# One row of PSUM banks for scores and for all other steps, in the first layer of a two-layer transformer kernel

### What does this kernel compute?

```python
def _L0_attn_ref(x, wq, wk_down, wv_down, wk_up, wv_up, wo):
    q = (x @ wq).reshape(Bq, Tq, N_KV, N_REP, HEAD_DIM)
    k_lat = (x @ wk_down).reshape(Bq, Tq, N_KV, D_LAT)
    v_lat = (x @ wv_down).reshape(Bq, Tq, N_KV, D_LAT)
    k = jnp.einsum('bkhl,ld->bkhd', k_lat, wk_up)
    v = jnp.einsum('bkhl,ld->bkhd', v_lat, wv_up)
    scores = jnp.einsum('bqhrd,bkhd->bhrqk', q, k) * scale
    scores = jnp.where(causal, scores, jnp.finfo(scores.dtype).min)
    probs = jax.nn.softmax(scores, axis=-1)
    y = jnp.einsum('bhrqk,bkhd->bqhrd', probs, v)
    return y.reshape(Bq, Tq, N_HEADS * HEAD_DIM) @ wo
...
def _L0_ffn_ref(x, w_gate, w_up, w_down):
    gate = fp4_linear(x, w_gate)
    y = fp4_linear(x, w_up)
    return fp4_linear(jax.nn.silu(gate) * y, w_down)
...
x = _layernorm(x + _L0_attn_ref(...))
x = _layernorm(x + _L0_ffn_ref(...))
x = _layernorm(x + _L1_attn_ref(...))
x = _layernorm(x + _L1_ffn_ref(...))
```

### What was edited?

The row of banks is chosen at each layer's first score and starts anew there: six banks (6, 7, 0, 1, 2, 3) for layer 0 and for the stretch that follows it, seven as before for layer 1. Until the first score, the steps go round banks 0 to 3 as before. The order of the steps, what each engine does and the sizes stay as they are; only the bank of a step in layer 0 and the release that it waits for are others.

```diff
--- before.py
+++ after.py
@@ -172,8 +172,8 @@
 
         ps = ctx.enter_context(nc.psum_tensor("ps", [P, 8, QC], f32))
         OUT_BANKS = (4, 5)
-        SIDE_BANKS, SCORE_BANKS = (0, 1, 2, 3), (6, 7)
-        ALL_BANKS = (5, 6, 7, 0, 1, 2, 3)
+        SIDE_BANKS = (0, 1, 2, 3)
+        ROW = ((6, 7, 0, 1, 2, 3), (5, 6, 7, 0, 1, 2, 3))
 
 
         ld = {n: sem("loaded_" + n) for n in ("x", "query", "keys", "attn0", "ffn0", "attn1", "moe", "const", "masks")}
@@ -558,20 +558,16 @@
 
         bank_of_side, bank_of_score, before_side, before_score, freed_at = [], [], [], [], []
         freed_by = [(side_free[b], 1) if b in SIDE_BANKS else None for b in range(8)]
-        uses, turn, shared = [1] * 4 + [0] * 4, 0, False
+        uses, turn, row = [1] * 4 + [0] * 4, 0, SIDE_BANKS
 
         for step in program:
             is_score = step[0] == "scores"
             if not is_score and not is_side(step):
                 continue
-            shared = shared or is_score and step[1] == 1
-            if shared:
-                bank = ALL_BANKS[turn % len(ALL_BANKS)]
-                turn += 1
-            elif is_score:
-                bank = SCORE_BANKS[len(bank_of_score) % len(SCORE_BANKS)]
-            else:
-                bank = SIDE_BANKS[len(bank_of_side) % len(SIDE_BANKS)]
+            if is_score and row != ROW[step[1]]:
+                turn, row = 0, ROW[step[1]]
+            bank = row[turn % len(row)]
+            turn += 1
             (before_score if is_score else before_side).append(freed_by[bank])
             (bank_of_score if is_score else bank_of_side).append(bank)
             if is_score:
```

### Where does the old version spend its time?

One profiled execution on the slowest core, in us unless ns is written; L12 is line 12 of the kernel. 1 busy time (PEld: TensorE's weight loads), 2 busy tenths in 40 slices (PEclk: granted clock), 3 DMA queues, 4 the chain that ended last, 5 costly groups with the idle time before them and its releaser, 6 DMA issues.

```text
span 1400.1 us, 19133 instructions
## 1 busy us (share of the span) xinstructions
PE 1272.8 (91%) x6337; PEld 556.0 (40%) x6337; DVE 1051.3 (75%) x2243; ACT 830.0 (59%) x1633; POOL 183.2 (13%) x299
## 2 busy tenths in 40 slices
PE   5699989999999965899999999999999999999885
PEld 3354445445443432433333433343433334334332
DVE  4667886887654558678888888899788888989423
ACT  3234436455455420178888666788666787788760
POOL 5110111103020120100000113000111000000033
PEclk8669999999999976689999999999999999999995
DMA  4110100000000000000000000000000000000000
GB/s 105 24 24 23 23 1 4 21 23 1 1 1 1 1 1 0 0 1 1 1 1 1 1 1 8 1 2 1 1 1 9 1 1 2 1 1 1 1 8 8
DMA packets 10738, 10.85 MB, mean 8 GB/s; under 512 B 2856, under 2 KB 7520, under 8 KB 10640
## 3 DMA queue, kind: packets, MB, share of 16 engines
q1 hardware_dynamic: 9632, 8.84, 2.5%
q0 software_dynamic: 1008, 0.79, 0.3%
HBM read 3.66 MB, written 1.05 MB: 3 GB/s over the span
## 4 chain that ended last, share of the span: by engine, by line
PE 72%; DVE 16%; ACT 4%; issue 4%; POOL 2%; SPq 1%; DMA 1%; DVEq 0%; POOLq 0%; ACTq 0%
PE ps L819 24%; PE ps L800 15%; PE ps L720 10%; DVE MP L1260 7%; PE ps L796 6%; PE ps L725 3%; PE ps L782 2%; ACT PR L1016 2%; PE ps L716 2%; PE ps L749 1%; DVE ps L1257 1%; PE ps L731 1%; PE ps L760 1%; PE ps L685 1%; POOL qc L1102 1%
## 5 line engine op out<-in xcount | busy, mean ns | idle before, releaser
L1016 ACT ACTIVATE PR<-ps 128x512 f32<-128x512 f32 (+2 forms) x1344 | 697.8, 587 | 371.7 <-PE ps L796 193.9
L1260 DVE TENSOR_REDUCE MP<-ps 128x1 f32<-128x512 f32 x1216 | 764.0, 682 | 141.9 <-PE ps L720 91.8
L819 PE MATMUL ps<-PR,V 128*32 128x512 f32 (+2 forms) x2688 | 433.8, 602 | 1.0 <-POOL PR L1095 0.6
L720 PE MATMUL ps<-KO,Q 64*128 64x512 f32 x1024 | 385.9, 467 | 18.3 <-DVE MP L1260 11.1
L800 PE MATMUL ps<-Q,KO 64*128 64x512 f32 x1024 | 340.9, 446 | 8.8 <-DMA Q<-MR 5.8
L800 PEld LDWEIGHTS ps<-Q,KO 64*128 64x128 f32 x1024 | 160.6, 186 | 292.9 <-issue 137.2
L720 PEld LDWEIGHTS ps<-KO,Q 64*128 64x128 f32 x1024 | 174.2, 191 | 101.2 <-DVE MP L1260 38.0
L725 PE MATMUL ps<-KO,QO 96*128 96x512 f32 (+2 forms) x320 | 125.5, 434 | 24.9 <-DVE QO L1241 10.0
L796 PE MATMUL ps<-QO,KO 97*128 97x512 f32 (+3 forms) x320 | 140.5, 453 | 3.6 <-DMA QO<-MR 2.4
L819 PEld LDWEIGHTS ps<-PR,V 128*32 128x32 f32 (+1 forms) x2688 | 74.1, 115 | 126.2 <-issue 59.9
L796 PEld LDWEIGHTS ps<-QO,KO 97*128 97x128 f32 x320 | 60.7, 196 | 129.7 <-ACT PR L1016 81.4
(11 more groups left out here) (191 smaller groups left out, 796.5 us busy)
## 6 DMA issues: line engine op xcount, KB each, us to landing
QO<-Q SPq DMA_DIRECT2D x72, 64.0 KB, 2.0
Q<-MR SPq DMA_DIRECT2D x64, 2.0 KB
result<-V SPq DMA_DIRECT2D x4, 256.0 KB, 2.3
H<-in_L_attn_wq SPq DMA_DIRECT2D x1, 512.0 KB, 3.5
HQT<-in_L_attn_wo SPq DMA_DIRECT2D x1, 512.0 KB, 5.9
ew<-in_L_ffn_expert_w POOLq DMA_DIRECT2D x1, 512.0 KB, 4.3
bq<-in_L_attn_bq POOLq DMA_DIRECT2D x12, 0.1 KB, 3.5
wd<-in_L_ffn_w_down SPq DMA_DIRECT2D x1, 176.0 KB, 4.8
```

Of the source, the lines that this page charges most:

```text
L720: last = nc.tensor.matmul(bank[:, :], Q1[rows, buf, h // 2, q * P:(q + 1) * P], KO1[rows, g, kc * QC:(kc + 1) * QC], start=True, stop=True)
L819: nc.tensor.matmul(dst, VO[layer][:, kt, g, :], PR[:, u % NP_RING, q0:QC], start=kt == 0, stop=kt == key_tiles(layer, c) - 1).then_inc(pv_ ...
L1016: nc.scalar.activation(PR[:, u % NP_RING, q0:QC], ps[:, bank_of_score[u], q0:QC], ACT.Exp, scale=SCALE[layer]).then_inc(exp_done, 1)
L1260: v.tensor_reduce(MP[:, buf, h, q, kc:kc + 1], bank[:, 0:w], AX, ALU.max).then_inc(free, 1)
```

### How fast was the old version?

| what | value |
|---|---|
| time, median of three runs | 1398.73 us |
| the profiled execution's own time | 1401.86 us |
| span of the profile | 1400.1 us |
| PE busy | 1272.8 us (91%) |
| DVE (VectorE) busy | 1051.3 us (75%) |
| ACT (ScalarE) busy | 830.0 us (59%) |
| granted TensorE clock, mean | 0.932 of full |

### What was predicted before the run?

The prediction took TensorE to bound layer 0, with VectorE close behind. Its terms, -1 (scores) - 1 (dense runs) + 3 (side steps) = +1 us, gave 1400 us, range 1391 to 1409 us.

### Did it help?

The kernel needs nearly the same time, 0.24% less.

The changed kernel takes 1398.66 us (median of 20 runs) beside 1399.93 us for the kernel before (20 runs, interleaved). The ratio taken over the runs is 0.9976, 95% interval 0.9967 to 0.9985, which is 3.3 us of 1400: a small gain that is clear of the scatter. The plain medians differ by only 1.3 us and the means by 2.6 us; the times of the kernel before lie in two clusters (11 runs from 1397.6 to 1400.1 us, 9 from 1401.8 to 1403.8 us), while no run of the changed kernel lies above 1400.4 us. The forecast was 1400 us, +1 us.

A forecast was written before the change was run, and what follows sets the result against it.

The forecast's parts named there:

- side steps at three banks: Where layer 0's scores and side steps alternate, a side step meets that of three places back, not four: counted +3 us.
- Scores: In layer 0, scores get about three banks of their own kind in place of two: 1 us gained.
- Dense runs of side steps: In layer 0's dense runs of side steps, six banks help where four were short: about 1 us gained.
- The stretch between the layers: Between 500 and 600 us six banks replace four, but running ahead brings quantised data no sooner: nothing counted.

### Why was the prediction wrong: a shared row doesn't fix the side steps at three banks?

(Side steps are those steps of TensorE, other than scores, that take a PSUM bank: the max steps, which are read by VectorE's reductions, the transposes, keys, values and feed-forward matmuls.) The prediction said: TensorE bounds layer 0; scores gain 1 us from having about three banks in place of two; dense runs of side steps gain 1 us; side steps elsewhere lose 3 us because they meet the side step of three places back instead of four; the stretch between the layers gives nothing; together +1 us, 1400 us. Measured was a ratio of 0.9976 (0.9967 to 0.9985), -3.3 us. The two numbers lie close together because every term was small, not because the mechanism was right.

**The cause of the measured outcome.** With one row, a bank goes to whichever kind of step comes next, so that dense runs of side steps get more than four banks when scores are rare, and TensorE, which bounds layer 0, waits less for banks. For the same work of layer 0 (100 to 350 us of the kernel before) its idle time fell from 16.1 to 12.3 us, while its busy time stayed (233.88 and 234.04 us) and its granted clock was no higher (0.98 before, 0.96 after). Waits for a bank that VectorE's reduction or the copy of keys had not yet freed fell from 6.7 us to 3.8 us between 60 and 500 us, and VectorE's instructions come 3.9 us earlier between 80 and 360 us. When the change was made in layer 0 alone they came 4.2 us earlier, the idle time was again 12.3 us, and the kernel took 0.9971 (0.9960 to 0.9982) of the time before. The number of banks is no rival: the six are the same before and after, and only their division differs. Parted two for scores and four for side steps they are the kernel before, parted three and three they took 1.0133 (1.0105 to 1.0162) of its time, shared 0.9976. Five banks parted two and three took 1.0115 (1.0093 to 1.0136), shared 1.0016 (1.0000 to 1.0032). That the dense runs are where the gain arises is read from the waits named below; no run changed them alone.

One place shows it instruction by instruction. The steps k1 (four of them, the keys of layer 1) and v1 stand close together in the list: of the six scores and side steps that end with v1, five are side steps. With four fixed banks v1 (L695) had to wait until ScalarE had copied the keys (TensorE of the kernel before):

```profile
212.92 1.02 PE L685 MATMUL ps<-XT,WK 128*128 128x512 f32 x2
213.38 0.63 PE L725 MATMUL ps<-KO,QO 96*128 96x128 f32 x1
214.96 1.05 PE L695 MATMUL ps<-WV1T,XT 128*128 128x32 f32 x8 [0.96 <-ACT KO L949]
```

In the shared row it follows at once (the changed kernel; v1 is L691 here):

```profile
211.33 1.02 PE L681 MATMUL ps<-XT,WK 128*128 128x512 f32 x2
211.79 0.62 PE L721 MATMUL ps<-KO,QO 96*128 96x128 f32 x1
212.25 1.03 PE L691 MATMUL ps<-WV1T,XT 128*128 128x32 f32 x8
```

**The step that failed: side steps at three banks, +3 us.** It took scores and side steps as alternating one to one. Counted in the list of steps, layer 0 has 444 side steps to 320 scores (441 to 315 without its first eight steps), so that side steps hold 6 x 444 / 764 = 3.5 of the six banks on average, and the number moves with the mix: of the six steps that end with a side step, four are side steps in 227 cases and five in 87, so that 314 of the 444 keep four banks or five and 130 fewer. Only 85 take a bank that the side step of two or three places back had, which the prediction took as the rule; 175 take one that a score had, and so wait for no reduction. Max steps of layer 0, which were to lose most, waited 3.0 us for reductions before and 1.5 us after; scores took on 1.3 us of such waits. So the term of +3 us measured about nothing, and with the gain of the dense runs below the sum turned to the other side.

**Its price would also have been wrong.** Had side steps really been held to three banks, the cost would have been 16 us instead of 3 or 4: with scores on two banks and side steps on three fixed ones the kernel took 1.0115 of the time before. The waits for reductions rose by only 5.1 us there (5.5 to 10.6), about as priced. Beside them TensorE ran at 1.2 GHz for about 32 us of the stretch from 103 to 369 us, against 10 us in the same work before, which is worth about 11 us (an estimate from the granted clocks, 0.94 and 0.98); some 4 us more of TensorE's busy time have no explanation. Whether the waits drew the clock down is not shown. Before it fell to 0.50 at 349 us TensorE had waited 1.6 us in 19 us, against 0.8 us in the same work of the kernel before, where it stayed at 1.00. But the kernel with the shared row, which waits less than the one before, spent more time at 1.2 GHz as well, about 20 us against 10 (clocks 0.96 and 0.98). No run held the clock and changed the waits.

**Scores: +1 us of gain expected, none that lasts.** The 1.3 us that scores waited for exponentials did go. But they stood near 417 us, just ahead of products that need the output banks copied out by ScalarE. TensorE's timeline of the kernel before (start, length, instruction, idle time before it):

```profile
416.69 0.50 PE L796 MATMUL ps<-QO,KO 97*128 97x512 f32 x1 [0.61 <-ACT PR L1016]
417.13 0.66 PE L819 MATMUL ps<-PR,V 128*64 128x128 f32 x8
418.43 1.17 PE L796 MATMUL ps<-QO,KO 97*128 97x512 f32 x2 [0.64 <-ACT PR L1016]
419.89 1.12 PE L819 MATMUL ps<-PR,V 128*64 128x512 f32 x2 [0.29 <-ACT OS L905]
```

The same products of the changed kernel:

```profile
415.25 1.97 PE L815 MATMUL ps<-PR,V 128*64 128x512 f32 x4 [2.32 <-ACT OS L901]
```

Both waits of the scores are gone, and the wait for the copy grew from 0.29 to 2.32 us: TensorE arrived earlier and waited there instead. Across 360 to 480 us the lead doesn't grow. With side steps on three fixed banks, a third bank for scores gave nothing either (1421 us with it, 1419 us without).

**Dense runs of side steps: right in kind, too small.** They were given 1 us. Where the kernel before waited for a bank at v1, at a transpose of H and at the transpose of X, five of the six scores and side steps that end there are side steps. Their waits for banks summed to 1.2 + 0.7 + 1.1 = 3.0 us before, and 0.3 us of them is left; 0.8 us comes back as the last one's wait for its own input. That is 1.9 us net, and the largest part of what layer 0 gained in the waits for banks.

**The stretch between the layers: right.** Six banks there alone took 1.0012 (0.9999 to 1.0026). TensorE's bank waits fell from 7.7 to 4.5 us, but its waits for quantised data rose by 5.9 us (16.1 + 3.7 to 19.1 + 6.6), since VectorE was the busy one: 42.89 of 50 us after the change, and 42.88 in the same work before it.

**What stays open.** The lead of a single pair of traces is not sharper than about 1.4 us: by so much did VectorE's instructions move between 80 and 360 us in the kernel whose layer 0 was left as before. That the gain is there rests on the runs; its size is less sure than its sign, with 1.3 us between the medians, 2.6 us between the means and 3.3 us by the ratio, and 4 us in the second set of runs for the change in layer 0 alone. Of the fall of 3.8 us in idle time (100 to 350 us), the waits for reductions and for the copy of keys make 2.8 us (5.6 to 2.8); the rest is spread over smaller waits. And each division of the banks was tried with one order of steps only.

### What carries over to other kernels?

Where an in-order engine makes two kinds of work that take PSUM banks, and their mix changes over time, try one shared row before parted sets of the same size: here six shared banks beat two and four by 0.24% and three and three by 1.6%, and five shared ones nearly matched two and four fixed. Cost such a change by counting both kinds in the actual list of steps, above all in the dense runs, instead of assuming that they alternate. When pricing fewer buffers for an engine that bounds the time, don't take the added waits for the whole cost: here they came to 5.1 us of 16, and the granted clock, lower in that trace, to about twice as much.

The Trainium skill, "Perfetto Trace Analysis", section "Optimizing Tensor Performance", advises that independent matmul groups rotate through different PSUM banks so that ScalarE and VectorE empty one while the next is filled. All kernels here do that; they show that which steps share the rotation can matter more than one bank more or less.

### What did the runs show of the hardware that was not expected?

- With side steps on three fixed banks, a small increase of short waits for reductions (from 5.5 us in 13 waits to 10.6 us in 25, none longer than 1.3 us) stood together with about 22 us more at 1.2 GHz, and a loss three times as long as what these waits grew by. The piece from 349 to 359 us was granted 0.50 where the same work had 1.00 in the kernel before.
- The clock doesn't follow the waits alone: the shared row cut TensorE's idle time in the same work from 16.1 to 12.3 us, and its granted clock there was 0.96 instead of 0.98.
- Waits repeat closely from run to run: the two kernels that share layer 0's banks both show 1.5 us for max steps behind masked reductions and 2.5 us for products behind the output copy, and the two with the old banks both show 1.7 and 1.3 us for masked reductions and exponentials. Unmasked reductions differ more in the latter pair, 1.3 and 1.7 us. A difference of over 0.5 us in one line of waits is thus readable here, where the runs of one kernel scatter by some 6 us.
